# Unread identity products on TensorE at the start of the first attention and between the mixture of experts and the linear attention

## The chip, the cores and the metric

The kernel runs on all 8 cores of one Trainium2 chip (trn2). Each core works through its own 4 of the 32 batches from the first instruction to the last, without talking to the others. The metric is the device time of the slowest core, in microseconds (us), for one execution.

## The reference

The program is a decoder of two layers over `x` of 32 batches x 128 tokens x 256 channels, with a context `ctx_1024` of the same shape. All is float32.

```
x = x + linear_attention_0(layernorm(x))          # 16 heads of 16, elu features, causal running sums
x = x + softmax_attention(layernorm(x), ctx, ctx) # 16 heads, no projections
x = x + mixture_of_experts(layernorm(x))          # 8 routed experts, top 2, and 2 shared ones, SwiGLU of 512
x = x + linear_attention_1(layernorm(x))          # 16 heads of 64, elu features, not causal
x = x + latent_attention(ctx, layernorm(x))       # 8 heads of 64, keys from ctx and x
x = x + bitnet_ffn(layernorm(x))                  # ternary weights, quantised activations, 1024 wide
```

Two pieces of it stand beside the change. The first is the start of layer 0:

```
qkv = layernorm(x) @ Wqkv.T + bqkv     # 256 -> 768: q and k as four tiles of 128 channels x 512 tokens, then v
q = (elu(q) + 1 + 1e-4) / 4;  k = elu(k) + 1 + 1e-4
```

The second is the end of the mixture of experts, `shared + routed`, whose second shared expert is computed last, and the start of the linear attention of layer 1: `q, k, v = layernorm(x) @ Wq, Wk, Wv`, 256 -> 1024 each.

## The kernel before, in words

Each core holds its 4 batches as `res`, 128 partitions (tokens) x 4 x 256. A core's five engines each have one instruction queue, written by hand; semaphores (`wait_ge`, `then_inc`) are all that orders them against each other. Nothing is scheduled by a planner: the order of the work on an engine is the order in which the code issues it.

There are two programs in a row. The first (`attentions_0`) is the linear attention and the softmax attention of layer 0. The second holds `mixture_of_experts`, `linear_attention_1`, the latent attention and the feed-forward block, queue behind queue, without a barrier between them.

Precision comes from splitting. A float32 matrix is cut into a high part (F32R, made by ScalarE) and a low part (made by VectorE), and `three_pass` (L112 to L116) multiplies hi by hi, hi by lo and lo by hi, so the projections show as rows of L114, L115 and L116. Other products are made in plain float32, as those of L639 are.

At the start of the first program (function `attentions_0`):
- GpSimd builds `k.ident`, a 128x128 float32 identity (L336, L340), and signals `ident_done`.
- VectorE takes the statistics of the four batches as `x` lands, GpSimd the inverse root (L160), VectorE the normalised `xn` (L171).
- TensorE waits for `ident_done`, then for each batch's `xn`, and transposes it into two banks called `ab_m` (L573, 8 transposes of 128x128).
- ScalarE makes the high part of the weights (L377) as soon as they land, then of the transposed tokens (L382); VectorE makes the low parts (L445, L454).
- TensorE waits for the low part of all tokens (`xlo_done`) and makes the four tiles of q and k, in the four banks `ring`, 6 products of 512 columns each, 24 in all; then the values (24 products of 256 columns), the mask and the scores (L597, L604) and nine unread products of 240 columns in bfloat16 (L615), which are there before the change too. `unread` is the name of a product whose result is overwritten and read by nobody.

Between the mixture of experts and the linear attention (functions `mixture_of_experts` and `linear_attention_1`): the last TensorE work of the experts is `down_shared(1, f)`, 48 products of 256 columns (tile `c_po`). VectorE adds the gathered rows of the routed experts and the shared result to `res` (L1366, L1368, L1374), takes the statistics, and normalises two batches (tile `d_xn`). TensorE waits for those (`xn_done` in `turn_in`, L1816), transposes them into `d_tp`, and waits for their high part (ScalarE, L1631) and low part (VectorE, L1694). Then it makes the keys of batch 0 in two halves (`project(0, 1, 0)` and `project(0, 1, 1)`, 6 products of 512 columns each, tile `d_pj`), turns in the other two batches (4 transposes, L1816 again), and goes on with values, queries and further batches.

Of the kernel before, what the change touches and what calls it, by code (L numbers as in the profile page):

```python
# [14 lines left out]
P = 128  # L15
# [5 lines left out]
CT = NB * P  # L21
# [90 lines left out]
def three_pass(e, out, w_hi, w_lo, x_hi, x_lo, first, last):  # L112

    e.matmul(out, w_hi, x_hi, start=first, stop=False)  # L114
    e.matmul(out, w_hi, x_lo, start=False, stop=False)  # L115
    return e.matmul(out, w_lo, x_hi, start=False, stop=last)  # L116

def res_tile(k, b):
# [76 lines left out]
def attentions_0(k, ahead):  # L196
# [67 lines left out]
    ring = [ps(f"ring{i}", [P, CT]) for i in range(4)]  # L264
# [302 lines left out]

    def tensor(pe):
        pe.wait_ge(ident_done, 1)
        for b in range(NB):  # L570
            pe.wait_ge(xn_done, b + 1)
            for c in range(KD):
                last = pe.transpose(pairs[b // 2][:, c, (b % 2) * P:(b % 2 + 1) * P], xn[:, b, c * P:(c + 1) * P], k.ident[:])  # L573
            last.then_inc(xt_done, 1)
        pe.wait_ge(xlo_done, NB)
        for j, n in enumerate(ORDER):
            pe.wait_ge(wlo_done, j // 2 + 1)
            for c in range(KD):
                last = three_pass(pe, ring[j][:], w_hi[:, c, batch(n)], w_lo[:, c, batch(n)], x_hi[:, c, :], x_lo[:, c, :],
                                  c == 0, c == KD - 1)  # L580
            last.then_inc(qk_done, 1)
        pe.wait_ge(wlo_done, 3)
        for b in range(NB):
            for c in range(KD):
                last = three_pass(pe, value_bank[b], x_hi[:, c, batch(b)], x_lo[:, c, batch(b)],
                                  w_hi[:, c, WV], w_lo[:, c, WV], c == 0, c == KD - 1)
            last.then_inc(v_done, 1)
# [122 lines left out]
        for b in range(NB):  # L710
            ahead.logits(pe, b, po[0])

    return Stage(sync, gpsimd, scalar, vector, tensor)

class ExpertsAhead:
# [145 lines left out]
    def first_products(self, pe, gate, up):  # L862
        pe.wait_ge(self.lo_done, 3)
        pe.wait_ge(self.xlo_done, 2)
        for n, to in enumerate((gate, up)):
            hi, lo = (w[:, n * KD * FH:(n + 1) * KD * FH].rearrange("p (c f) -> p c f", c=KD) for w in (self.hi0, self.lo[0]))
            for c in range(KD):
                three_pass(pe, to[:, 0:2 * P], hi[:, c, 0:P], lo[:, c, 0:P], self.x_hi[:, c, 0:2 * P], self.x_lo[:, c, 0:2 * P],
                           c == 0, c == KD - 1)
# [12 lines left out]
def mixture_of_experts(k, ahead, following):  # L882
# [79 lines left out]
    p1, p2 = zip(*((ps(f"p1{i}", [P, CT]), ps(f"p2{i}", [P, CT])) for i in range(2)))  # L962
    mixed, yb = ps("mixed", [P, CT]), ps("yb", [P, CT])
    p1, p2, mixed = (ahead.gate_bank, p1[1]), (ahead.up_bank, p2[1]), ahead.logit_bank
# [424 lines left out]
    def tensor(pe):  # L1389
# [17 lines left out]
        def down_shared(e, f):  # L1407
            pe.wait_ge(glo_done, KF * e + f + 1)
            hi, lo = (w[e][:, O3 + f * D:O3 + (f + 1) * D] for w in (w_hi, w_lo))
            for b in range(NB):  # L1410
                s = slice(b * P, (b + 1) * P)
                last = three_pass(pe, sums[b], g_hi[e][:, f, s], g_lo[e][:, f, s], hi, lo,
                                  e == 0 and f == 0 and b % 2 == 0, e == NSH - 1 and f == KF - 1 and b % 2 == 1)
            if f == KF - 1:
                last.then_inc(shared_down, 1)
# [110 lines left out]
            up_shared(1, h)  # L1526
        for f in range(KF):
            down_shared(1, f)

    return Stage(sync, gpsimd, scalar, vector, tensor)  # L1530

def linear_attention_1(k, following):
# [40 lines left out]
    pj = [ps(f"pj{i}", [P, CT]) for i in range(2)]  # L1574
# [236 lines left out]
    def tensor(pe):  # L1811
        def turn_in(p):
            for b in ln.tiles(p):
                pe.wait_ge(xn_done, b + 1)
                for c in range(KD):
                    last = pe.transpose(tp[p][:, 2 * c + b % 2, :], xn[:, b, c * P:(c + 1) * P], k.ident[:])  # L1816
                last.then_inc(xt_done, 1)

        turn_in(0)

        def query(n):
            pe.wait_ge(k.next_lo, 6)
            pe.wait_ge(xlo_done, NB)
            if n % HQ < 2:
                pe.wait_ge(v_done, 2 * (n // HQ) + 1 + n % HQ)
            else:
                pe.wait_ge(qer_done, n - 1)
            f = slice(n * P, (n + 1) * P)
            for c in range(KD):
                last = three_pass(pe, pj[n % 2][:], w_hi[0][:, c, f], w_lo[0][:, c, f], x_hi[:, c, :], x_lo[:, c, :],  # L1830
                                  c == 0, c == KD - 1)
            last.then_inc(q_done, 1)
# [98 lines left out]
        out(3)  # L1931

    return begin, Stage(sync, gpsimd, scalar, vector, tensor)

# [775 lines left out]
def program(nc, dram):  # L2711
    with ExitStack() as ctx:
        k = Kernel(nc, ctx, dram)
        ahead = ExpertsAhead(k)
        attentions = attentions_0(k, ahead)
        k.open_banks.close()
        run_block(k, [attentions])
        k.give_back()
        k.res_done = {s: k.sem(f"{s}_res_done") for s in "cdef"}
        weights = k.space(W_BASE, "w_")  # L2720
        hi = [weights(f"attn1_hi{n}", [P, KD * IN1], F32R)[:] for n in range(3)]
        lo = [weights(f"attn1_lo{n}", [P, KD * IN1], F32R)[:] for n in range(3)]
        k.attn1_hi = hi + [weights("attn1_hi3", [P, KD * IN1], F32R)[:]]
        k.attn1_lo = lo + [weights("attn1_lo3", [P, KD * IN1], F32R)[:]]
        quantise, ffn_begin, ffn = bitnet_ffn(k)
        k.open_banks.close()
        latent_begin, latent = latent_attention(k, quantise, ffn_begin)
        k.open_banks.close()
        linear_begin, linear = linear_attention_1(k, latent_begin)
        k.open_banks.close()  # L2730
        experts = mixture_of_experts(k, ahead, linear_begin)
        k.open_banks.close()
        run_block(k, [experts, linear, latent, ffn])
        k.give_back()
# [76 lines left out]
```

## Time and profile before

| | us |
|---|---|
| median of the 3 timed runs (lowest, highest) | 424.51 (417.08, 433.26) |
| the profiled execution, its own time | 420.63 |
| its span, first to last instruction of the slowest core (core 4) | 418.9 |
| spans of the eight cores | 412.0 to 418.9 |
| TensorE busy on core 4 | 377.0 (90%) |
| VectorE, ScalarE, GpSimd busy on core 4 | 260.8, 195.5, 72.2 |

The span is counted from the first to the last instruction of one core; 1.7 us of the execution's own time lie around it. PE is TensorE's matmul row, PEld its weight loads, DVE is VectorE, ACT ScalarE, POOL GpSimd.
### The profile page before, as it was taken

Reading aid. Unit: us, or ns where it says so; the run is one execution under the profiler, and the core shown is the slowest. Engines: PE = TensorE matmul, PEld = TensorE weight load, DVE = VectorE, ACT = ScalarE, POOL = GpSimd, SP = SyncE. Lnnn points to the kernel's source line nnn. Section 1 sums busy time; section 2 is a strip of 40 time slices with the busy share of each in tenths; the row PEclk is TensorE's granted clock in tenths of the full one; section 3 lists DMA queues with packets and bytes.
Section 4 is the critical chain, followed back from the end, with each engine's and each line's share of the span. In section 5 each row is a group of like instructions: output and inputs, shape, how many; then the busy total and the mean of one; then the engine's idle time right before and its main releaser. Section 6 shows DMA issues by size and latency. Waiting matters only on the chain.

```text
span 418.9 us, 6704 instructions; the slowest of 8 cores (412.0 to 418.9 us)
## 1 busy us (share of the span) xinstructions
PE 377.0 (90%) x2408; PEld 321.6 (77%) x2409; DVE 260.8 (62%) x629; ACT 195.5 (47%) x399; POOL 72.2 (17%) x104
## 2 busy tenths in 40 slices
PE   1989999998999999999996799997997999998673
PEld 1767777788889999999986577787985779997332
DVE  4653576564863343443368666799778878666694
ACT  3651047773622233555564186435445645444372
POOL 4470122110170000000036620103023000000000
PEclk9995699997999999999999599999998999999889
DMA  7992196001622945110344820001042000000001
GB/s 160 247 327 63 38 311 257 2 0 21 282 102 49 340 145 161 42 35 13 127 147 103 197 94 0 2 2 52 2 196 106 0 0 2 2 1 2 0 0 52
DMA packets 15317, 38.53 MB, mean 92 GB/s; under 512 B 3882, under 2 KB 10548, under 8 KB 13108
## 3 DMA queue, kind: packets, MB, share of 16 engines
q1 hardware_dynamic: 14516, 35.99, 27.0%
q0 software_dynamic: 768, 2.10, 1.8%
q8 instruction: 20, 0.33, 0.3%
q14 instruction: 13, 0.11, 0.1%
HBM read 32.58 MB, written 5.51 MB: 91 GB/s over the span
## 4 chain that ended last, share of the span: by engine, by line
PE 50%; DVE 16%; issue 5%; ACT 2%; POOL 1%; POOLq 0%; DVEq 0%; ACTq 0%
PE ab_ring L1452 7%; PE c_yb L1469 6%; PE c_p L1452 6%; PE d_pj L114 3%; PE d_pj L116 3%; PE d_pj L115 3%; PE e_sc L2267 3%; PE e_po L2296 2%; PE e_pj L114 2%; PE e_pj L115 2%; PE e_pj L116 2%; PE d_pkv L1863 1%; DVE el_xn L171 1%; PE ab_po L1429 1%; PE e_pj L2316 1%
## 5 line engine op out<-in xcount | busy, mean ns | idle before, releaser
L1062 POOL DMA_INDIRECT cy_yg<-moe_outs,cz_slot_row x8 | 9.9, 1236 | 93.7 <-DMA moe_outs<-ca_xn 91.6
L624 PEld LDWEIGHTS ab_po<-ab_v,ab_wt 128*128 128x128 f32 x128 | 19.7, 229 | 3.6 <-issue 3.2
L422 ACT ACTIVATE ab_late_pr<-ab_ring,ab_mx 128x128 f32<-128x128 f32 x64 | 18.3, 376 | 3.1 <-DVE ab_mx L502 3.1
L624 PE MATMUL ab_po<-ab_v,ab_wt 128*128 128x17 f32 x128 | 19.1, 284 | 0.0
L502 DVE TENSOR_REDUCE ab_mx<-ab_ring 128x4 f32<-128x512 f32 x16 | 11.0, 690 | 10.9 <-PE ab_ring L639 9.8
L2267 PE MATMUL e_sc<-ee_kt,eq_qt 128*128 128x256 f32 x64 | 16.9, 389 | 0.7 <-DVE el_pr L2179 0.6
L639 PE MATMUL ab_ring<-ab_km,ab_late_qt 128*128 128x512 f32 x32 | 16.9, 611 | 0.0
L114 PE MATMUL d_pj<-w_attn_hi,d_x_hi 128*128 128x512 f32 x32 | 14.8, 462 | 1.8 <-DVE d_x_lo L1694 1.5
L2175 DVE TENSOR_REDUCE el_mx<-e_sc 128x2 f32<-128x512 f32 x16 | 11.0, 688 | 8.4 <-PE e_sc L2267 8.3
L2296 PE MATMUL e_po<-ee_v,el_pt 128*128 128x65 f32 x128 | 16.1, 269 | 0.0
L2158 ACT ACTIVATE el_pr<-el_pr 128x512 f32<-128x512 f32 x16 | 10.1, 630 | 13.0 <-DVE el_pr L2179 13.0
L2296 PEld LDWEIGHTS e_po<-ee_v,el_pt 128*128 128x128 f32 x128 | 15.6, 192 | 0.3 <-issue 0.2
L660 PEld LDWEIGHTS ab_po<-ab_v,ab_wt 128*128 128x128 f32 x128 | 15.4, 192 | 0.0
L660 PE MATMUL ab_po<-ab_v,ab_wt 128*128 128x17 f32 x128 | 15.3, 254 | 0.0
L1469 PE MATMUL c_yb<-cr_resident,cu_tg 128*128 128x256 f32 x64 | 15.1, 379 | 0.0
L1452 PEld LDWEIGHTS ab_ring<-cu_xg,cw_w 128*128 128x128 f32 x128 | 14.9, 192 | 0.2
L1452 PEld LDWEIGHTS c_p<-cu_xg,cr_resident 128*128 128x128 f32 x128 | 14.9, 192 | 0.2
L1452 PEld LDWEIGHTS ab_ring<-cu_xg,cr_resident 128*128 128x128 f32 x128 | 14.8, 192 | 0.2
L1452 PE MATMUL ab_ring<-cu_xg,cr_resident 128*128 128x128 f32 x128 | 14.9, 275 | 0.0
L1452 PE MATMUL c_p<-cu_xg,cr_resident 128*128 128x128 f32 x128 | 14.9, 275 | 0.0
L1452 PE MATMUL ab_ring<-cu_xg,cw_w 128*128 128x128 f32 x128 | 14.9, 275 | 0.0
L1295 DVE SCALAR_TENSOR_TENSOR cu_tg<-c_p,ca_b,cu_ts 128x128 f32<-128x128 f32 x16 | 4.5, 344 | 16.3 <-ACT cu_ts L1093 16.3
(451 smaller groups left out, 1118.2 us busy)
## 6 DMA issues: line engine op xcount, KB each, us to landing
cr_resident<-in_moe_w SPq DMA_DIRECT2D x8, 1536.0 KB, 9.8
ca_raw<-in_moe_w SPq DMA_DIRECT2D x2, 1536.0 KB, 16.8
cl_next_raw<-in_attn_w SPq DMA_DIRECT2D x2, 1024.0 KB, 5.2
moe_rows<-ca_xn SPq DMA_DIRECT2D x1, 1920.0 KB, 18.9
cx_xrow<-moe_rows SPq DMA_DIRECT2D x11, 128.0 KB, 3.9
moe_outs<-cu_yrow SPq DMA_DIRECT2D x8, 128.0 KB, 1.7
cn_next_raw<-in_attn_w SPq DMA_DIRECT2D x1, 1024.0 KB, 4.9
cm_next_raw<-in_attn_w SPq DMA_DIRECT2D x1, 1024.0 KB, 5.3
```

The source lines that it names most:

```text
L114: e.matmul(out, w_hi, x_hi, start=first, stop=False)
L115: e.matmul(out, w_hi, x_lo, start=False, stop=False)
L116: return e.matmul(out, w_lo, x_hi, start=False, stop=last)
L422: last = act.activation(pr[:, u % 4, j, :], units[u % 2][:, j, :], ACT.Exp, bias=mx[:, u % 4, j:j + 1])
L502: dve.tensor_reduce(mx[:, u % 4, :], units[u % 2], AX.X, ALU.max, negate=True).then_inc(mx_done, 1)
L624: last = pe.matmul(po_heads[b % 2][:, h, 0:H0E + 1], wt[:, b % 2, 4 * i + n, :], v1[:, b, h, :], start=True, stop=True)
L639: pe.matmul(units[u % 2], qt[:, b, g // 2, :], km[:, g // 2, four(g), batch(b)], start=True, stop=True).then_inc(sc_done, 1)
L660: last = pe.matmul(po_heads[b % 2][:, h, 0:H0E + 1], wt[:, b % 2, h, :], v2[:, b, h, :], start=True, stop=True)
L1452: last = pe.matmul(to[u % 2][:, f * TILE:(f + 1) * TILE], w[:, n, c, f * P:(f + 1) * P], xg[t // GROUP % 2][:, c, r], start=c == 0, stop=c ...
L1469: last = pe.matmul(y_bank, tg[t % 2][:, f, :], w[:, f, :], start=f == 0, stop=f == KF - 1)
L2267: last = pe.matmul(sc[u % 2][:, j, :, :], qt[:, w % 2, m, s], kt[:, m, b, :, :], start=True, stop=True)
L2296: last = pe.matmul(po[half][:, h % 4, 0:HD + 1], pt[:, b % 2, w, j, i, :], v1[:, b, i, h, :], start=i == 0, stop=i == SRC - 1)
```

## The change

Four calls of one new helper go into TensorE's queue. Each product multiplies the float32 identity by itself, laid out four times side by side (512 columns), into a bank that is overwritten before anybody reads it. No other engine's queue has a new instruction, and no wait is added.

```diff
+def unread_products(pe, k, bank, n):
+
+    for _ in range(n):
+        pe.matmul(bank.rearrange("p (n t) -> p n t", t=P), k.ident[:], k.ident[:].unsqueeze(1).broadcast_to([P, CT // P, P]),
+                  start=True, stop=True)
...
     def tensor(pe):
         pe.wait_ge(ident_done, 1)
+        unread_products(pe, k, ring[0][:], 6)
         for b in range(NB):
             pe.wait_ge(xn_done, b + 1)
...
             last.then_inc(xt_done, 1)
+        unread_products(pe, k, ring[0][:], 3)
         pe.wait_ge(xlo_done, NB)
...
         for f in range(KF):
             down_shared(1, f)
+        unread_products(pe, k, p1[1][:], 8)
...
         turn_in(0)
+        unread_products(pe, k, pj[0][:], 3)
```

TensorE's queue at the start of the first program, before. `ab_m` are the banks of the transposed tokens, `ab_ring` the bank of the first tile of q:

```order
L573 MATMUL ab_m<-ident,ab_xn 128x128 x8
L114 MATMUL ab_ring<-ab_x_hi,ab_w_hi 128x512
L115 MATMUL ab_ring<-ab_x_lo,ab_w_hi 128x512
L116 MATMUL ab_ring<-ab_x_hi,ab_w_lo 128x512
L114 MATMUL ab_ring<-ab_x_hi,ab_w_hi 128x512
```

and now (L122 is the new helper, L581 the former L573):

```order
L122 MATMUL ab_ring<-ident 128x512 x6
L581 MATMUL ab_m<-ident,ab_xn 128x128 x8
L122 MATMUL ab_ring<-ident 128x512 x3
L114 MATMUL ab_ring<-ab_x_hi,ab_w_hi 128x512
L115 MATMUL ab_ring<-ab_x_lo,ab_w_hi 128x512
```

Six products stand ahead of the transposes and three between them and the first projection.

TensorE's queue at the end of the experts (`c_po`) and the start of the linear attention (`d_tp`, `d_pj`), before:

```order
L115 MATMUL c_po<-cb_lo_53,cg_g_hi 128x256
L116 MATMUL c_po<-cl_hi_1622,cg_g_lo 128x256
L1816 MATMUL d_tp<-ident,d_xn 128x128 x4
L114 MATMUL d_pj<-w_attn_hi_1520,d_x_hi 128x512
L115 MATMUL d_pj<-w_attn_lo_1523,d_x_hi 128x512
```

and now (L1826 is the former L1816):

```order
L115 MATMUL c_po<-cb_lo_53,cg_g_hi 128x256
L116 MATMUL c_po<-cl_hi_1631,cg_g_lo 128x256
L122 MATMUL c_p<-ident 128x512 x8
L1826 MATMUL d_tp<-ident,d_xn 128x128 x4
L122 MATMUL d_pj<-ident 128x512 x3
L114 MATMUL d_pj<-w_attn_hi_1529,d_x_hi 128x512
```

Eight products stand between the experts' last product and the transposes, three between those and the keys. The order of everything else is as it was.

## Rows read from the trace of the kernel before

**Rows 1.** The page: TensorE's busy time; the granted clock in 40 slices.

```profile
PE 377.0 (90%) x2408; PEld 321.6 (77%) x2409; DVE 260.8 (62%) x629; ACT 195.5 (47%) x399; POOL 72.2 (17%) x104
...
PEclk9995699997999999999999599999998999999889
```

**Rows 2.** The cores: span and mean granted clock.

```profile
core 1: 418.0 us, clock 0.965
...
core 4: 418.9 us, clock 0.945
...
die 1 (median of its cores): 413.1 us, clock 0.961
```

**Rows 3.** Timeline, core 4, 0 to 14 us: start, duration, engine, line, operation.

```profile
1.44 0.29 POOL L340 TENSOR_SCALAR_AFFINE_SELECT ident<-ident 128x128 f32<-128x128 f32 x1 [0.24 <-POOL minus_half L338]
...
7.01 2.04 PE L573 MATMUL ab_m<-ident,ab_xn 128*128 128x128 f32 x8 [7.01 <-DVE ab_xn L171]
...
9.41 1.07 ACT L382 ACTIVATE ab_x_hi<-ab_m 128x512 fp32r<-128x512 f32 x2
...
10.14 1.28 DVE L454 TENSOR_TENSOR ab_x_lo<-ab_m,ab_x_hi 128x512 fp32r<-128x512 f32 x2
...
11.48 0.79 PE L114 MATMUL ab_ring<-ab_x_hi,ab_w_hi 128*128 128x512 f32 x1 [2.43 <-DVE ab_x_lo L454]
```

**Rows 4.** Timeline of TensorE, core 4, where the distance between products halves.

```profile
13.78 0.63 PE L116 MATMUL ab_ring<-ab_x_hi,ab_w_lo 128*128 128x512 f32 x1
14.20 0.46 PE L114 MATMUL ab_ring<-ab_x_hi,ab_w_hi 128*128 128x512 f32 x1
14.49 0.39 PE L115 MATMUL ab_ring<-ab_x_lo,ab_w_hi 128*128 128x512 f32 x1
...
18.35 0.28 PE L114 MATMUL ab_po<-ab_w_hi,ab_x_hi 128*128 128x256 f32 x1
```

**Rows 5.** The same on core 0: first product, first at full rate, first value product.

```profile
11.76 0.79 PE L114 MATMUL ab_ring<-ab_x_hi,ab_w_hi 128*128 128x512 f32 x1 [2.76 <-DVE ab_x_lo L454]
...
18.17 0.39 PE L114 MATMUL ab_ring<-ab_x_hi,ab_w_hi 128*128 128x512 f32 x1
...
20.22 0.28 PE L114 MATMUL ab_po<-ab_w_hi,ab_x_hi 128*128 128x256 f32 x1
```

**Rows 6.** Timeline of TensorE, core 4, 60 to 63 us: plain float32 products and transposes.

```profile
60.97 0.64 PE L648 MATMUL ab_ring<-ident,ab_late_pr 128*128 128x128 f32 x4
61.44 0.38 PE L670 MATMUL ab_m<-ident,ab_xn 128*128 128x128 f32 x2
61.66 1.02 PE L639 MATMUL ab_ring<-ab_km,ab_late_qt 128*128 128x512 f32 x2
62.52 0.96 PE L624 MATMUL ab_po<-ab_v,ab_wt 128*128 128x17 f32 x8
```

**Rows 7.** Core 4's slow stretch (windows); first score of L639 on core 5.

```profile
30.00:50.00 20.00, 20.00 (x113) 15.32 (x112) 7.22 (x19) 1.36 (x3) 1.45 (x2) 0.57 0.20 62
...
47.55 1.10 PE L639 MATMUL ab_ring<-ab_km,ab_late_qt 128*128 128x512 f32 x2
```

**Rows 8.** The same score on core 4.

```profile
54.22 1.10 PE L639 MATMUL ab_ring<-ab_km,ab_late_qt 128*128 128x512 f32 x2
```

**Rows 9.** Timeline, core 4: end of the experts, start of the linear attention.

```profile
226.79 0.28 PE L116 MATMUL c_po<-cl_hi,cg_g_lo 128*128 128x256 f32 x1
231.36 1.11 PE L1816 MATMUL d_tp<-ident,d_xn 128*128 128x128 f32 x4 [4.28 <-DVE d_xn L171]
234.01 0.80 PE L114 MATMUL d_pj<-w_attn_hi,d_x_hi 128*128 128x512 f32 x1 [1.54 <-DVE d_x_lo L1694]
...
239.30 0.75 PE L1816 MATMUL d_tp<-ident,d_xn 128*128 128x128 f32 x4
```

**Rows 10.** The same place on core 0, TensorE: last expert product, second transposes.

```profile
221.83 0.28 PE L116 MATMUL c_po<-cl_hi,cg_g_lo 128*128 128x256 f32 x1
...
233.73 0.60 PE L1816 MATMUL d_tp<-ident,d_xn 128*128 128x128 f32 x4
```

## The prediction

> **What bounds the kernel now.** I read the page first, then the cores, then the timeline at the two places of the change. The page's busy times say that TensorE works in 90% of the slowest core's span, with no other engine above 62% [rows 1]. So time added to TensorE's queue, or taken out of it, mostly reaches the end. The page's clock line is nines nearly throughout, with a pair of low slices (5 and 6 tenths) after 31 us, another 5 near 230 us and shallow ones between [rows 1]. The list of cores shows what sets the metric: the median core of die 1 takes 413.1 us, core 1 418.0 and core 4, the slowest, 418.9, with the lowest mean clock [rows 2]. Part of the time is thus a matter of when a core is granted its clock, and the slowest of eight is taken.
>
> The timeline says at which places TensorE starts slow. At the start, core 4 has the identity at 1.73 us (1.44 + 0.29), transposes from 7.01, and then waits for the low part of the tokens until 11.48 [rows 3]. Its products of 512 columns stand 0.42 us apart (13.78 to 14.20) and from 14.49 on some 0.23: the level rises from 1.2 to 2.4 GHz at about 14.3, 2.8 us after the first projection [rows 4]. On core 0 the first at full rate starts at 18.17, 6.4 us after the first [rows 5]. At the other place, TensorE's last expert product starts at 226.79, the transposes at 231.36 after 4.28 us of idleness, the keys at 234.01; twelve products then take until 239.30, 0.44 each, so nearly all run at 1.2 GHz [rows 9].
>
> **What one added product costs.** It is a plain float32 product of 512 columns, and such products stand in this trace: one of L639 shows as two records, and from its start to that of the next operation it is 0.86 us (61.66 to 62.52) at 2.4 GHz [rows 6]. That is nearly four times the 0.23 of a product of `three_pass` (nine in 2.05 us) [rows 5]. At 1.2 GHz I take twice, 1.72. The lower bound, if a product whose two operands are the identity showed as one record, is 0.43. I take 0.86, since shape and type are those of L639. So the six and three at the start are 7.7 us of work at full rate and the eight and three 9.5. What counts is how much of it lies in time in which TensorE waits anyway, and what it gives back.
>
> **The start.** The six may begin at about 1.8. How long they run at 1.2 GHz isn't in the trace; by the two cores it is 2.8 to 6.4 us from the start of steady work, and I take 4.6. Work done in t us at the low level saves nothing but delays by t/2: the six end at 1.8 + 5.2 + 2.3 = 9.3 (8.4 to 10.2). The transposes were ready to start at 7.01, so they are late by 2.3. They run warm, 0.12 each (four in 60.97 to 61.44) [rows 6], and end at 10.2. Behind them ScalarE and VectorE make high and low parts of the second pair, 0.53 and 0.64 each (1.07 and 1.28 for two) [rows 3], so the tokens are ready at about 11.7 instead of 11.4. But TensorE doesn't get there: the three more take 2.6 and end at 12.8 (11.9 to 13.7). The first projection is thus late by 1.3 on core 4 and by 1.0 on core 0, where it was at 11.76 [rows 5].
>
> It gets back the cold part of the 24 products: they took 18.35 - 11.48 = 6.9 us on core 4 [rows 3, 4] and 20.22 - 11.76 = 8.5 on core 0 [rows 5], and 24 x 0.228 = 5.5 warm. The gain is 1.4 to 3.0, middle 2.2; less the delay of 1.2, the start is worth -1.0 us (-2.9 to +0.8). Everything behind it follows TensorE, so I let this reach the end in full. What releases TensorE here is VectorE [rows 3], not a transfer.
>
> **The second place.** The eight start right behind the last expert product, with TensorE warm, and are 8 x 0.86 = 6.9 us long. The idle time that they fill is 4.28. They end at 226.91 + 6.9 = 233.8, and the transposes, ready at 231.36, are late by 2.4. The transposes then take 0.5; the three take 2.6 and end at 236.9, against a first key product at 234.01 [rows 9]. The high and low parts wouldn't ask for so much: transposes to first key product were 2.65 with a cold clock, so the tokens are ready at about 236.1. Twelve warm products take 2.8 instead of 5.3, so the second transposes start at 239.7, against 239.30: +0.4 us. On core 0, whose clock rose earlier, the same distance from the last expert product, 11.9 us [rows 10], becomes 7.0 + 0.5 + 2.6 + 2.8 = 12.9: +1.0. I take +0.6. So at this place the products cost about what they give: 9.5 us of work put into a hole of 4.28 and one of 1.54.
>
> **The sum.** 420.63 - 1.0 + 0.6 = 420.2 us. It is made against the profiled execution's own time; that lies 3.9 below the median of the runs shown, 424.51, and within their 417.08 to 433.26. Two per cent, 8.5 us, is about what a measurement of this kernel can tell from no change.
>
> The page TensorE: Matmul & The Clock Gate of the Trainium skill says (Part 1: The HAM clock gate) that the cost of the ramp is under 1% of a typical span, and that one shouldn't fit to a certain number of slow matmuls, as it varies from run to run. That speaks against this change: 1% is 4.2 us here for the whole ramp, an estimate from the page. The rows bear the order of size out: 1.4 to 3.0 at the first place and some 2.5 at the second are to be had at most, before anything is paid.
>
> **Rivals.** (1) The clock doesn't rise on these products. Then the start is 6 x 1.72 = 10.3 (end 12.1), transposes 2.0 [rows 3], three more 5.2: the first projection at 19.3, +7.8 us, and no faster. At the second place, if the level falls too, 13.8 + 1.1 + 5.2 end at 247.0, against 234.01: +13.0. Together 441 us. It is decided by the level while the nine at the start run. Against it: L639's products run among identity transposes, at full rate [rows 6]. The same page (Part 4: PE-mode transpose) says that transposes against the identity don't count as a busy TensorE for the gate; these products are not in that mode, so by that rule the rival doesn't follow.
>
> (2) A slow stretch falls on a core that is already late. Between 30 and 50 us core 4 is granted 0.57 with TensorE busy all the time [rows 7]; its first L639 is at 54.22 [rows 8], core 5's at 47.55 [rows 7], so the stretch costs 6.7 us. The added products shift what TensorE does before it. If the same stretch comes to a core with core 1's other delays, its span is 418.0 + 6.7 = 424.7 instead of 418.9, and the time 420.2 + 5.8 = 426.0: slower than before. It decides as soon as one more core reads under 0.6 there.
>
> (3) The stretch goes away on the late cores, because TensorE enters the attention warmer. Then the slowest core is near the median of 413.1 [rows 2]: 420.2 - 5.8 = 414.4. For it: the clock at that place differs between cores, so it hangs on something that can move. Against it: the thin products in it are unchanged.
>
> (4) A product is one record, 0.43 us. Then the six end at some 6 us, the three fit before the tokens are ready, and the start gives 2.2; at the second place eight take 3.4 and fit into 4.28, three take 1.3 within 1.54, and 2.5 come back with 0.6 of the transposes. That is 420.63 - 5.3 = 415.3. Against it: L639's two records [rows 6].
>
> **How the numbers follow.** The forecast 0.62, (1) 0.06, (2) 0.15, (3) 0.12, (4) 0.05. The forecast's own range is 418 to 422.5. Cases (2) to (4) widen it to 414 to 426, and the spread of the runs shown (417 to 433) to 412 to 429. Faster by over 2% (under 412.1) needs (3) or (4) at the low end of the spread of the runs: 0.06. Slower by over 2% (above 429.1) is (1), and a part of (2) if two cores are hit: 0.10. Within 2%: 0.84.
>
> **What would show it.** In the profile after: at L122, 18 records at the start with distances of 0.86 and then 0.43 us, the first projection near 12.8 with all 24 at 0.23; at the second place 16 records of 0.43 from 226.9 on, transposes of L1826 7.0 us behind the last expert product, first key product 10.0 behind it, and no 1.2 GHz between. Wrong would be: a first projection above 14, or one at its old time; keys less than 8 us behind the last expert product; a slowest core above 424 or below 414 whose clock between 30 and 50 us tells (2) or (3).

## The result, and the profile after

The changed kernel is slower: 437.88 us in the median of ten runs (434.38 to 450.56), against 428.73 in ten runs of the kernel before (416.13 to 466.47). The ratio is 1.0516 [1.0491, 1.0541], with the 95% interval in brackets here and below; it is larger than that of the medians because it compares undisturbed runs, 416 to 417 us for the kernel before and just two, 438.1 and 438.4, for the changed one. Two are few for the size; for the direction, none of the 14 executions of the changed kernel is under 434. The forecast was 420.2 us, with a range of 412 to 429. The profiled execution's own time is 437.99 us, its span 436.2.

The page, in its busy times and clock line, answers to [rows 1]:

```profile
PE 406.3 (93%) x2449; PEld 338.4 (78%) x2449; DVE 262.1 (60%) x629; ACT 195.4 (45%) x399; POOL 73.2 (17%) x104
...
PEclk9995555999589999999999999999998999999897
```

There are 41 TensorE records more (20 products of two records each, and one that is in one trace and not in the other) and 29 us more busy time, though the added work is 20 x 0.86 = 17 us. The clock line says where the rest is: the pair of low slices after 31 us has become four fives in a row, and the low slice near 230 us is gone. The list of cores, each with span and mean granted clock, answers to [rows 2]:

```profile
core 0: 409.3 us, clock 0.981
core 1: 436.2 us, clock 0.920
core 2: 432.1 us, clock 0.930
core 3: 412.2 us, clock 0.982
core 4: 434.3 us, clock 0.910
core 5: 433.6 us, clock 0.910
core 6: 411.7 us, clock 0.976
core 7: 435.9 us, clock 0.920
```

This list is the main reading: there are two kinds of cores, and the metric takes the slowest. Cores 0, 3 and 6 take 409.3 to 412.2 us, the fastest of before 412.0; cores 1, 2 and 7 are 20 to 27 us behind them. Cores 4 and 5 are late for another reason, which is left aside: they are granted 0.81 from 132 to 288 us, a disturbance of a pair of cores that also comes and goes with the kernel before.

Core 0 and core 1 run the same program. TensorE's timeline on core 0 at the start:

```profile
1.77 7.00 PE L122 MATMUL ab_ring<-ident 128*128 128x512 f32 x12 [1.77 <-POOL ident L347]
8.60 1.04 PE L581 MATMUL ab_m<-ident,ab_xn 128*128 128x128 f32 x8
9.47 2.74 PE L122 MATMUL ab_ring<-ident 128*128 128x512 f32 x6
11.96 0.50 PE L114 MATMUL ab_ring<-ab_x_hi,ab_w_hi 128*128 128x512 f32 x1
...
17.53 0.28 PE L114 MATMUL ab_po<-ab_w_hi,ab_x_hi 128*128 128x256 f32 x1
...
20.41 1.04 PE L606 MATMUL ab_ring<-ab_below,ab_ident_b 128*128 128x512 bf16 x4
```

and on core 1, where it goes on to the weighting of the values (L633):

```profile
1.77 8.30 PE L122 MATMUL ab_ring<-ident 128*128 128x512 f32 x12 [1.77 <-POOL ident L347]
9.90 1.04 PE L581 MATMUL ab_m<-ident,ab_xn 128*128 128x128 f32 x8
10.78 2.74 PE L122 MATMUL ab_ring<-ident 128*128 128x512 f32 x6
12.95 0.80 PE L114 MATMUL ab_ring<-ab_x_hi,ab_w_hi 128*128 128x512 f32 x1
...
21.72 1.04 PE L606 MATMUL ab_ring<-ab_below,ab_ident_b 128*128 128x512 bf16 x4
...
30.25 0.96 PE L633 MATMUL ab_po<-ab_v,ab_wt 128*128 128x17 f32 x8
31.28 1.52 PE L633 MATMUL ab_po<-ab_v,ab_wt 128*128 128x17 f32 x8
32.63 1.87 PE L606 MATMUL ab_ring<-ab_below,ab_ident_b 128*128 128x512 bf16 x4
```

A product is two records (x12 for six), and the transposes take 1.04 for eight records where it was 2.04 [rows 3]: the level is up when they start. The six end 1.3 us later on core 1 than on core 0. A later rise delays what follows by only half as much, so the rise itself is twice as far apart: the first change of level that the trace records is at 4.97 us on core 0 and at 7.60 on core 1. The scores (L606) are still 1.3 later. Then, on core 1, a group of thin products (L633, eight records of 17 columns) that took 0.96 takes 1.52, and everything behind it runs at half rate. The windows of both cores (us, then busy time and records of PE, PEld, DVE, ACT, POOL, then granted clock, DMA share, GB/s), core 1 first:

```profile
32.00:74.00 42.00, 42.00 (x177) 33.00 (x178) 16.97 (x48) 6.21 (x17) 4.72 (x7) 0.50 0.45 170
76.00:110.00 34.00, 34.00 (x239) 27.57 (x239) 20.43 (x61) 24.64 (x77) 6.32 (x10) 1.00 0.01 1
```

and core 0:

```profile
32.00:74.00 42.00, 41.70 (x305) 33.52 (x302) 28.60 (x81) 22.23 (x68) 8.71 (x13) 1.00 0.43 168
```

For 42 us core 1 is granted 1.2 GHz throughout, with TensorE busy in 42.00 of them: no wait in this stretch keeps the level low. It gets through 177 records, core 0 through 305. How late that makes it can be read off the same operation on both. The records of L648 (second attention, scores) and of L1438 (gather of the experts) on core 0, with least, median and most ns of one and the first and last start:

```profile
L648 PE MATMUL ab_ring<-ab_km,ab_late_qt x32: 592/592/676, 45.2 to 80.9; 128*128 128x512 f32 x32
...
L1438 PE MATMUL ab_po<-cu_place,ch_xt_hi x16: 280/283/384, 109.8 to 122.4; 128*128 128x256 f32 x16
```

and on core 1:

```profile
L648 PE MATMUL ab_ring<-ab_km,ab_late_qt x32: 592/595/1201, 60.1 to 103.0; 128*128 128x512 f32 x32
...
L1438 PE MATMUL ab_po<-cu_place,ch_xt_hi x16: 278/283/387, 134.7 to 147.3; 128*128 128x256 f32 x16
```

It is 1.3 us at the scores, 14.9 at L648's first record, 22.1 at its last and 24.9 at the experts (a second stretch at 1.2 GHz, from 110 to 123 us, adds the last piece), of a difference of 26.9 between the spans.

At the second place, between the experts and the linear attention, TensorE's timeline on core 0 reads, against [rows 9, 10]:

```profile
217.79 0.28 PE L116 MATMUL c_po<-cl_hi,cg_g_lo 128*128 128x256 f32 x1
217.91 7.03 PE L122 MATMUL c_p<-ident 128*128 128x512 f32 x16
224.77 0.60 PE L1826 MATMUL d_tp<-ident,d_xn 128*128 128x128 f32 x4
225.21 2.74 PE L122 MATMUL d_pj<-ident 128*128 128x512 f32 x6
227.39 0.80 PE L114 MATMUL d_pj<-w_attn_hi,d_x_hi 128*128 128x512 f32 x1
...
230.57 0.60 PE L1826 MATMUL d_tp<-ident,d_xn 128*128 128x128 f32 x4
```

The second transposes stand 12.8 us behind the last expert product, 11.9 before.

### The profile page after: what moved, and what is told of

Same layout as the page of the kernel before. It is cut to its first block, busy times and chain, and to the rows that moved or that the text cites. A ratio compares the mean times of both kernels' runs of the same rounds, so it can differ in the third digit from the quotient of the medians.

```text
span 436.2 us, 6784 instructions; the slowest of 8 cores (409.3 to 436.2 us)
## 1 busy us (share of the span) xinstructions
PE 406.3 (93%) x2449; PEld 338.4 (78%) x2449; DVE 262.1 (60%) x629; ACT 195.4 (45%) x399; POOL 73.2 (17%) x104
## 4 chain that ended last, share of the span: by engine, by line
PE 52%; DVE 14%; issue 5%; ACT 1%; POOL 1%; POOLq 0%; DVEq 0%; ACTq 0%
PE ab_ring L1461 7%; PE c_yb L1478 6%; PE c_p L1461 6%; PE e_sc L2278 3%; PE d_pj L114 2%; PE d_pj L116 2%; PE d_pj L115 2%; PE e_po L2307 2%; PE e_pj L114 2%; PE e_pj L115 2%; PE e_pj L116 2%; PE c_p L122 2%; DVE f_h L2588 1%; PE d_pkv L1874 1%; DVE f_ha L2594 1%
## 5 line engine op out<-in xcount | busy, mean ns | idle before, releaser
L633 PEld LDWEIGHTS ab_po<-ab_v,ab_wt 128*128 128x128 f32 x128 | 26.5, 297 | 6.2 <-issue 5.8
L633 PE MATMUL ab_po<-ab_v,ab_wt 128*128 128x17 f32 x128 | 25.0, 335 | 0.0
L509 DVE TENSOR_REDUCE ab_mx<-ab_ring 128x4 f32<-128x512 f32 x16 | 11.1, 691 | 18.6 <-PE ab_ring L648 17.7
L648 PE MATMUL ab_ring<-ab_km,ab_late_qt 128*128 128x512 f32 x32 | 20.6, 730 | 0.0
L414 ACT ACTIVATE ab_wt<-ab_ring 128x512 f32<-128x512 f32 x16 | 9.6, 600 | 13.9 <-PE ab_ring L657 13.7
L669 PEld LDWEIGHTS ab_po<-ab_v,ab_wt 128*128 128x128 f32 x128 | 15.4, 192 | 0.0
L669 PE MATMUL ab_po<-ab_v,ab_wt 128*128 128x17 f32 x128 | 15.3, 254 | 0.0
L1461 PEld LDWEIGHTS ab_ring<-cu_xg,cw_w 128*128 128x128 f32 x128 | 14.9, 192 | 0.2
L1461 PEld LDWEIGHTS c_p<-cu_xg,cr_resident 128*128 128x128 f32 x128 | 14.9, 192 | 0.2
L1461 PE MATMUL ab_ring<-cu_xg,cr_resident 128*128 128x128 f32 x128 | 14.9, 275 | 0.0
L1461 PE MATMUL c_p<-cu_xg,cr_resident 128*128 128x128 f32 x128 | 14.9, 275 | 0.0
L1461 PE MATMUL ab_ring<-cu_xg,cw_w 128*128 128x128 f32 x128 | 14.9, 275 | 0.0
```

The source lines that it names most:

```text
L509: dve.tensor_reduce(mx[:, u % 4, :], units[u % 2], AX.X, ALU.max, negate=True).then_inc(mx_done, 1)
L633: last = pe.matmul(po_heads[b % 2][:, h, 0:H0E + 1], wt[:, b % 2, 4 * i + n, :], v1[:, b, h, :], start=True, stop=True)
L648: pe.matmul(units[u % 2], qt[:, b, g // 2, :], km[:, g // 2, four(g), batch(b)], start=True, stop=True).then_inc(sc_done, 1)
L669: last = pe.matmul(po_heads[b % 2][:, h, 0:H0E + 1], wt[:, b % 2, h, :], v2[:, b, h, :], start=True, stop=True)
L1461: last = pe.matmul(to[u % 2][:, f * TILE:(f + 1) * TILE], w[:, n, c, f * P:(f + 1) * P], xg[t // GROUP % 2][:, c, r], start=c == 0, stop=c ...
```

## The experiments

Two theories stood at first. **A**: the products at the start move the moment at which TensorE's level rises against the thin products of the first attention, and the cores on which it comes badly fall to 1.2 GHz at some 31 us and stay there. **B**: what decides is TensorE's idle time behind the first scores, which the shift made longer or put elsewhere. A third cause, the second place, is told from both by taking the places apart. "The long stretch" below is 1.2 GHz from about 31 us for over 40 us. In the lists of cores of all executions, which have no trace each, I count a core as having it where its span is above 427 us with a mean clock of 0.915 to 0.936: 45 of the 112 core executions of the changed kernel (14 executions, each with two or more). The bounds fit kernels with products at the second place, whose spared cores have a mean clock near 0.976. Without them it is near 0.96, and a core with the stretch can read under 0.915, as a core granted 0.81 does; so for those kernels the count is too low. It gives none of 336 for the kernel before. There a second sign helps: the cores granted 0.81 come in pairs, so a core above 427 us beside a partner under 422 points to the long stretch. The kernel before has two such (435.2 us at 0.913 beside 413.0, and 434.7 at 0.914 beside 411.2) in 168 pairs, the changed kernel 24 in 56.

**Each place alone.** The start without the second place:

```diff
-        unread_products(pe, k, p1[1][:], 8)
...
-        unread_products(pe, k, pj[0][:], 3)
```

> Only the nine products at the start are added (six ahead of the transposes, three behind); nothing between the experts and the linear attention. Theory: the loss comes from the long stretch at 1.2 GHz that begins at 31 us on some cores (41 to 44 us long on cores 1, 2 and 7 of the profiled execution of the changed kernel, spans 432 to 436), and the products at the start alone bring it: slowest core 432 to 438, the undisturbed cores at 409 to 413. Rival (the second place is to blame, its eleven products delay the keys): the slowest core falls back to 412 to 419, no stretch longer than 20 us at 31 us.

434.93 us in the median of six (433.55 to 437.03). Four of the profiled cores (0, 1, 5, 6) have the long stretch; 11 of 48 core executions are counted, and five more single late cores, at 0.905 to 0.914 beside partners at 0.964 to 0.968, likely have it too. So the start brings it. The second place without the start:

```diff
-        unread_products(pe, k, ring[0][:], 6)
...
-        unread_products(pe, k, ring[0][:], 3)
```

> Only the eleven products between the experts and the linear attention are added. Theory: no long stretch at 31 us beyond the one of up to 17 us that the kernel before has; time of the kernel before within 1%, undisturbed cores within 1 us of its 412 to 414. By my forecast for this place each core loses 0.4 to 1.0 us there. Rival (second place to blame): 5% slower.

436.62 in the median of four, with a lowest of 417.17: too few runs in too wide a spread for a time. But its profile has something that I did not expect: seven cores take 410.7 to 414.0 us, and one, core 1, 433.6, with this row in its windows:

```profile
32.00:46.00 14.00, 14.00 (x69) 11.23 (x68) 4.85 (x12) 1.36 (x3) 0.73 (x1) 0.50 0.23 76
```

The start is here as in the kernel before. So without products at the start the long stretch can come as well, only seldom (1 of 32 here, and likely the two of 336 above): the products at the start didn't create it, they made it common.

**One product more, one less.** Three between the transposes and the projections become four:

```diff
-        unread_products(pe, k, ring[0][:], 3)
+        unread_products(pe, k, ring[0][:], 4)
```

> The changed kernel with four products instead of three between the transposes and the first projection, so everything behind them starts 0.86 us later. Theory (what counts is when the thin products of the first attention start, counted from the rise of the level, not how much is added): the late cores move away from the interval in which the 41 us stretch starts; it becomes rare or short, and the slowest core falls to 412 to 420, faster than the changed kernel although work is added. Rival (the added load itself brings the level down): the stretch stays or gets more frequent, slowest core 436 or more.

416.53 us in the median of ten (416.18 to 441.1), ratio to the kernel before 0.999 [0.9975, 1.0005]. One product more on every core, and the time is 21 us below the changed kernel's 437.88. One core execution of 80 counts as having the long stretch. All eight spans of the profile lie between 411.9 and 414.7. The core whose level rose last is core 6, with transposes at nearly the time of core 1 above; its timeline:

```profile
1.77 8.09 PE L122 MATMUL ab_ring<-ident 128*128 128x512 f32 x12 [1.77 <-POOL ident L347]
9.70 1.04 PE L581 MATMUL ab_m<-ident,ab_xn 128*128 128x128 f32 x8
10.57 3.60 PE L122 MATMUL ab_ring<-ident 128*128 128x512 f32 x8
...
22.37 1.04 PE L606 MATMUL ab_ring<-ab_below,ab_ident_b 128*128 128x512 bf16 x4
```

and its window:

```profile
32.00:74.00 42.00, 41.70 (x305) 33.26 (x305) 28.08 (x79) 20.74 (x64) 8.72 (x13) 1.00 0.57 174
```

The scores stand 12.67 us behind the transposes, against 11.82 on core 1 of the changed kernel, and the level holds. It holds before 80 us on all 40 cores of the five profiles with six and four (the other four follow below), though their transposes start as late as 9.99. The other direction, two:

```diff
-        unread_products(pe, k, ring[0][:], 3)
+        unread_products(pe, k, ring[0][:], 2)
```

> The changed kernel with two products instead of three between the transposes and the first projection: everything behind starts up to 0.86 us earlier. Theory of the place in time: more cores are hit than in the changed kernel (more than the half of 52 in 112 core spans above 430), or the stretch comes in other lengths; slowest core 432 to 438. Rival (load): fewer cores hit, slowest core nearer to that of before.

438.0 in the median of five (436.88 to 440.12), and the long stretch on six of the profiled cores, not three. Their transposes start at 8.98 to 9.46 us; the core without (6) has 8.44, and core 1 (9.54) has one of 17 us only. The windows of core 3 (8.98) and core 6 show the border, first core 3:

```profile
32.00:46.00 14.00, 14.00 (x67) 10.90 (x66) 5.30 (x14) 1.36 (x3) 0.73 (x1) 0.50 0.12 37
```

then core 6:

```profile
32.00:46.00 14.00, 14.00 (x125) 11.96 (x117) 10.78 (x30) 3.10 (x7) 2.74 (x4) 1.00 0.43 155
```

Half a microsecond in the start of the transposes, one in the rise of the level, decides over 20 us. By the starts of the transposes the profiled cores sort as follows:

| kernel | with the long stretch | without |
|---|---|---|
| 6 and 2 | 8.98, 9.16, 9.24, 9.33, 9.39, 9.46 | 8.44 (and 9.54: 17 us) |
| 6 and 3 (changed kernel) | 9.41, 9.78, 9.90 | 8.60, 8.60, 8.70, 9.18, 9.33 |
| 6 and 3, start alone | 9.41, 9.51, 9.52, 9.58 | 8.82, 8.85, 8.95, 8.96 |
| 6 and 4 | none | 8.45 to 9.70 |

In each row the late cores are hit, and each product that delays the thin ones by a further 0.86 us lets later cores through. That is what theory A asks for.

**The idle time behind the first scores.** Theory B, on both kernels: 18 unread products in place of nine fill it.

```diff
-                for _ in range(9):
+                for _ in range(18):
                     unread(po_heads[0])
```

> The changed kernel with 18 instead of 9 unread bfloat16 products behind the first scores (L624), which lie in the 1.14 us in which TensorE waits for ScalarE there. If that idle gap is what brings the level down at 31 us: no core has a long stretch, slowest core 412 to 418. If the thin products behind it (17 columns, L633) do it whatever the gap holds: 432 to 438 as before, with the same cores hit, those whose level rises late.

437.99 in the median of six (436.68 to 438.27). The long stretch is there as before (16 of 48 core executions), profiled on cores 0 and 1, whose transposes start at 9.82 and 9.68. On core 0 the wait behind the products is 0.15 us, where core 1 of the changed kernel has 1.14:

```profile
23.67 2.15 PE L624 MATMUL ab_po<-ab_below,ab_ident_b 128*128 128x240 bf16 x18
25.98 1.02 PE L606 MATMUL ab_ring<-ab_below,ab_ident_b 128*128 128x512 bf16 x4 [0.15 <-ACT ab_wt L409]
```

and yet its window is

```profile
32.00:46.00 14.00, 14.00 (x68) 11.23 (x69) 4.85 (x12) 1.36 (x3) 0.73 (x1) 0.50 0.09 28
```

Core 6 of this profile is an experiment that nobody made. Its transposes start at 9.97, later than on any core that was hit, but its weights landed late, and the first projection waited for their low part and that of the tokens until 15.13:

```profile
15.13 0.50 PE L114 MATMUL ab_ring<-ab_x_hi,ab_w_hi 128*128 128x512 f32 x1 [1.54 <-DVE ab_x_lo L461]
```

From the rise to the scores it has 1.6 to 1.7 us more than cores 0 and 1, with no product added for it, and the level holds.

> The kernel before with the same 18 instead of 9. If the gap is the cause: the falls at 31 to 34 us, which its cores 1, 3, 4, 6 and 7 had in the profiled execution, are gone, and runs above 430 become rare, as the timed runs of the kernel before, spread from 416 to 437, would lose their upper part. If the thin products are the cause: falls at 31 to 34 us on some cores still, spread as before.

Ratio 0.9979 [0.9931, 1.0028], and two of the profiled cores still fall for a short time at 31.3 us. Theory B falls with these two.

**The thin products themselves.** If the fall comes of what TensorE runs from 20 to 31 us, denser work there should keep the level up with nothing moved at the start. The groups of thin products (function `weigh`) get four unread products between them, not two:

```diff
-                for _ in range(2):
+                for _ in range(4):
                     unread(po_heads[b % 2])
```

> The changed kernel with four instead of two unread products behind each group of thin products of the first attention (9 places, 18 products of 0.10 to 0.12 us more, about 2 us, all on TensorE's path). If the thinness of this part of the attention is what lets the level fall and keeps it down: no long stretch, slowest core 413 to 419. If only the place in time matters: the groups behind the fall come 0.2 us later each, and some cores are still hit, 432 to 440.

431.86 in the median of six (418.18 to 463.3), ratio 1.0032 [0.9967, 1.0096]. No core execution of 48 counts as having the long stretch (one, 425.2 us at 0.949 beside 415.0, may have a shorter one), though cores 0 and 3 have transposes at 9.67 and 9.70, where those of the kernels with six and three were hit. Core 3's window:

```profile
32.00:46.00 14.00, 14.00 (x127) 11.60 (x127) 8.84 (x23) 2.24 (x5) 2.02 (x3) 1.00 0.20 62
```

That fits thinness as the cause, but doesn't show it, because the edit also moves the later groups: core 3's fourth group of L633 starts at 31.74, where core 1 of the kernel with 18 fill products, with transposes at 9.68, has it at 31.0. That is 0.7 us, nearly the 0.86 by which one product more at the start freed nearly every core. What the run does show is that work added inside the thin part spares cores that the start had put on the wrong side. Spared cores (spans under 422 us, here and below) take 414.6 us in the median, those of the changed kernel 411.1; the price is less than these 3.5, since the spared cores of the changed kernel are those whose level rose early.

**Five.** Under theory A the border goes on moving, so at five it should be the early cores that fall:

```diff
-        unread_products(pe, k, ring[0][:], 3)
+        unread_products(pe, k, ring[0][:], 5)
```

> The changed kernel with five products instead of three between the transposes and the first projection: everything behind is 1.72 us later. In the changed kernel the cores with the long stretch were those on which the distance of the products at L122 halved late, 6.6 us or more into the span, and with two products instead of three those from 5.75 on. Theory (the time from the rise to the thin products decides): late cores are free now, and if any are hit it is the early ones (rise before 5 us), a change of side; slowest core 414 to 420 in most runs. Rival (added load, monotone): with four it was gone, so it stays gone, no core hit, slowest core 417 to 418. Rival (luck of the runs with four): the late cores are hit as in the changed kernel, 432 to 438.

440.78 in the median of five (440.04 to 448.03), on a chip where the kernel before stood at 449.67 and no ratio came about, so the time says nothing. The profile does. The core with the earliest transposes, core 3, falls (for 17 us); three others at 8.87 to 9.02 fall for some 3 us; four at 9.26 to 10.03 don't. The window of core 3 (8.83):

```profile
32.00:46.00 14.00, 14.00 (x73) 11.21 (x72) 4.85 (x12) 1.36 (x3) 0.73 (x1) 0.53 0.19 57
```

and of core 7 (9.96):

```profile
32.00:46.00 14.00, 14.00 (x129) 11.73 (x128) 8.56 (x24) 2.25 (x6) 2.02 (x3) 1.00 0.33 89
```

It is the reverse of the table above. (In the other executions one core, 436.9 us at 0.920 beside a partner at 416.3, likely has the long stretch; no trace shows where its level rose.)

The traces of the kernels with six products ahead of the transposes say what the cores with a fall share. From the first rise of the level to the first scores pass:

| profiled cores, thin products as they were | rise to scores, us |
|---|---|
| 15 with the long stretch (6 and 2, 6 and 3 with and without the second place, 18 fill products) | 13.95 to 14.59 |
| without a fall, the same kernels, and all 40 with 6 and 4 | 14.70 to 16.42 |
| 6 and 5, without a fall (four) | 15.71 to 16.45 |
| 6 and 5, fall of 3 or 17 us (four) | 16.73 to 16.92 |

Two cores stand apart: core 1 of six and two (13.87) falls for 17 us only, and core 5 with 18 fill products (15.50) falls for 3 us, while core 3 beside it (15.53) doesn't. But for these two the time from the rise to the thin part tells who falls, with a border on either side, and added load alone doesn't. In the kernel with four between the groups three cores stand at 14.31 to 14.53 and are spared.

**Is there a version that beats both?** With six and four at the start, the second place left out:

```diff
-        unread_products(pe, k, ring[0][:], 3)
+        unread_products(pe, k, ring[0][:], 4)
...
-        unread_products(pe, k, p1[1][:], 8)
...
-        unread_products(pe, k, pj[0][:], 3)
```

> Six and four products at the start, none between the experts and the linear attention. By the traces the second place costs 0.4 to 1.2 us (first gather product 25.5 us behind the last expert product with the products, 24.3 to 25.1 without). Theory: slowest core 0.4 to 1.2 us below that of the kernel with six, four, eight and three (416.5 median), so 415.3 to 416.1, and no long stretch. If the second place is worth something: 416.5 or more.

424.46 in the median of four (414.83 to 433.57), ratio 0.9947 [0.9888, 1.0005], profiled spans 410.9 to 413.0. The interval holds no change. Once more:

> Six and four products at the start, none at the second place, once more and with more rounds, beside the kernel with five and one at the second place on the same chip. The interval of the first time (0.9888 to 1.0005 of the kernel before) didn't tell it from no change; expected 0.993 to 0.998, slowest core 414.5 to 415.8, no stretch longer than 14 us before 80 us.

434.63 in the median of eight (432.04 to 449.59), the kernel before 449.67 on the same chip, with no ratio. Then with fewer products at the second place, five and one, so that they fit into the two waits there:

```diff
-        unread_products(pe, k, ring[0][:], 3)
+        unread_products(pe, k, ring[0][:], 4)
...
-        unread_products(pe, k, p1[1][:], 8)
+        unread_products(pe, k, p1[1][:], 5)
...
-        unread_products(pe, k, pj[0][:], 3)
+        unread_products(pe, k, pj[0][:], 1)
```

> Six and four products at the start; at the second place five ahead of the transposes and one behind them, instead of eight and three. By the rows five are 4.3 us, which fit into the 4.28 us of idle time there, and one is 0.86 of the 1.54. If my reading is right that this place lost because its products are longer than its two holes: transposes at their old 4.57 us behind the last expert product, first key product at 6.7 to 7.0, second transposes at 9.6 to 10.0 (12.5 before, 12.8 in the changed kernel), so each core gains 1.5 to 2.7 us over the kernel with eight and three: slowest core 413.5 to 415.3. If the level falls although the holes are nearly filled, or the gain is lost to ScalarE and VectorE behind it: 415.5 or more.

435.88 in the median of seven (434.46 to 451.04), again without a ratio. TensorE's timeline of the second place on core 0:

```profile
221.65 0.28 PE L116 MATMUL c_po<-cl_hi,cg_g_lo 128*128 128x256 f32 x1
221.77 4.45 PE L122 MATMUL c_p<-ident 128*128 128x512 f32 x10
...
231.63 0.60 PE L1826 MATMUL d_tp<-ident,d_xn 128*128 128x128 f32 x4
```

The second transposes are 10.0 us behind the last expert product: 2.8 less than with eight and three, 1.9 less than before the change. It doesn't hold on every core: on core 3 of this kernel they are 11.1 behind, and 12.5 in its second profile. Again:

> The kernel with six and four at the start and five and one at the second place, once more. In its first profile the undisturbed cores had spans of 408.8 to 413.3 and the first gather product 22.8 to 23.9 us behind the last expert product (24.3 to 25.1 before), but that chip gave no undisturbed run of either kernel, so there is no ratio. Expected: slowest core of undisturbed runs 413 to 415.5, 0.990 to 0.996 of the kernel before, no stretch longer than 14 us before 80 us. If it is at 416.5 or more, the gain at the second place is lost behind it.

436.00 in the median of eight (434.37 to 484.62), the kernel before 434.88 (433.7 to 475.34), no ratio either. Over both, the spared cores have medians of 410.3 and 410.7 us with a maximum of 414.8, those of the kernel before 413.1 with some at 415 to 419, and none of 120 core executions counts as having the long stretch. That speaks for a gain of 2.4 to 2.8 us on a core that nothing disturbs; as a time of the kernel it isn't established.

## Why the prediction was wrong

**What one product costs**: right. Two records, and eight products from 217.91 to the next operation at 224.77, 0.86 each. Rival (4) is out.

**The start**: right in mechanism and size. The transposes start at 8.60 to 9.90 us where I had 9.3 (8.4 to 10.2), the first projections at 11.65 to 12.95, mean 12.3, where I had 12.8. The projections then run at full rate: on core 0 the first value product is at 17.53, 2.7 us ahead of its 20.22 [rows 5]. At the scores the mean of the eight cores is 20.99, 22.24 before: 1.25 us gained, the forecast 1.0. Rival (1), that the level wouldn't rise on these products, is out with that.

The Trainium skill says on its page TensorE: Matmul & The Clock Gate (Part 1: The HAM clock gate) that the number of slow matmuls at a start varies from run to run. The trace agrees, from core to core of one execution: the transposes start over a spread of 1.3 us. I used that spread as a bound of a sum, and it was the switch.

**The second place**: right. The windows of 226 to 240 us read 1.00 on all cores but the pair at 0.81, where they read 0.63 to 0.77 before; the transposes are 7.0 us behind the last expert product, the keys 9.6 (I had 10.0), the second transposes 12.8 (12.9). At the first product of keys and values (L1874, before L1863) it has cost 0.4 to 1.2 us a core; the forecast was 0.4 to 1.0.

**The step that failed** is the one between them: "Everything behind it follows TensorE, so I let this reach the end in full." On core 0, which keeps its level, it does: the gain of 2.7 us is still 2.7 at the experts' gather (109.79, before 112.47). It is 2.7 in the span too (409.3, before 412.0), though not the same 2.7: it is 4.0 at the last expert product (217.79, before 221.83), and what follows takes 1.3 of it back. But at 31 us lies a stretch of thin products in which the level is near its edge, and the shift pushed three profiled cores of eight over it, for over 40 us each. I had seen that stretch [rows 7], and written it down as rival (2) with the right place and the right sign for its decision, one more core under 0.6. Both its numbers were mis-sized. The price, 6.7 us from core 4's stretch of before [rows 7, 8], is 21 to 25 (432.1 to 436.2, spared cores 411.1): I took the stretch's length as given, when it is what changes. Even for that length 6.7 was too low, as core 4 was 1.5 us ahead of core 5 at the first scores (21.23, core 5 22.75): by these rows it cost 8.2. And the chance, 0.15, took one core being hit as one event; 45 of 112 core executions are hit, and at 0.4 for each core, taken apart, the chance that all eight escape is 0.6 to the eighth, under 2%. A maximum over eight turns a risk of a core into a near certainty of the kernel.

Of rival (3), that the stretch goes away, the cores that are spared show the other half. Before, five of the eight profiled cores fall for some 3 us or more at 31 to 34 us (windows of 31 to 36 us at 0.54 to 0.75), in the changed kernel none but the three that stay down. The median of the spared cores is 2.0 us below that of before (411.1 against 413.1), but that isn't the worth of the change: these are the cores whose level rose early. With six and four, where nearly no core is picked out, the median is 413.1, as before.

On the same subject the page TensorE: Matmul & The Clock Gate of the Trainium skill (Part 1, HAM oscillation — how this bites in real kernels) puts the fallen level of one kernel down to waits for transfers between short groups of matmuls. That isn't what happens here: 42.00 us of 42.00 are busy at 1.2 GHz, the level fell inside a group of thin products (31.28 on core 1), and filling the last wait ahead of it down to 0.15 us changed nothing.

What stays open: whether it is the thinness of the products that lets the level fall, which the run with four between the groups fits but doesn't single out; why the long stretch ends where it does, after 41 to 44 us on all the cores that have it, and why some falls last 3 or 17 us. No experiment was made on what TensorE does at its end.

## What to carry over

Read a change in when TensorE reaches full rate as a change of phase: list each core's granted clock over the stretches of thin products behind it, not only the time gained ahead of them. Where the slowest of eight cores is the metric, what is the chance for one core becomes a near certainty for the kernel. And where a kernel sits on such an edge, try one filler more and one less: here the same idea cost 5% with three products and nothing with four, while more fill in the thin stretch itself spared all profiled cores at a price under 3.5 us. And where only some cores are spared, don't read the worth of a change off them: they are picked by what is being measured.

## What the hardware did unasked

The level can stay at 1.2 GHz for over 40 us with TensorE shown as busy throughout, and the same program on the core beside it holds 2.4 GHz through the same stretch (rows of cores 1 and 0 above). When the level first rises, from one start at 1.77 us, differs by 2.6 us between cores of one execution (4.97 to 7.60). And pairs of cores, not whole dies, are granted 0.81 for long stretches; core 4's window, with core 5 the same:

```profile
132.00:288.00 156.00, 155.63 (x821) 134.88 (x821) 72.61 (x166) 63.46 (x137) 21.77 (x18) 0.81 0.29 90
```
